# Softmax row sums of layer 0's attention: from a VectorE reduction to ScalarE's accumulated exponentials

## What was changed

The one exponential of a round becomes eight, one for each block s and group g, on 128 partitions by n elements each. Each also writes the sum of its output along the row into `row_sum`. DVE's reduction and its semaphore `summed` go; the reciprocal waits for the exponentials' semaphore, which now counts eight per round. PE waits before each transposed unit: a unit that lies in the first block for the first four of the round's exponentials, any other for all eight.

```diff
             def turn(m, part):
                 n = len(units(m))
                 half = (n + 1) // 2
-                pe.wait_ge(expd, m + 1)
                 for u in range(part * half, min(n, half + part * half)):
                     t = turns(m) + u
+                    first_block = m % NP and u < n // 2 or m % NP == 2 and u == 0
+                    pe.wait_ge(expd, 2 * GROUPS * m + (GROUPS if first_block else 2 * GROUPS))
                     if t >= 2:
                         pe.wait_ge(copied, copies_through(t - 2))
...
-            def row_sums(m):
-                b, j = place(m)
-                dve.wait_ge(expd, m + 1)
-                dve.tensor_reduce(row_sum[:, b % 2, :, 2 * j:2 * j + 2], split(prob[:, m % 2, 0, :], m), AX.X, ALU.add).then_inc(summed, 1)
-
             def invert(b):
-                dve.wait_ge(summed, NP * (b + 1))
+                dve.wait_ge(expd, 2 * GROUPS * NP * (b + 1))
                 dve.reciprocal(row_inv[:, b % 2, :, :], row_sum[:, b % 2, :, :]).then_inc(inv_ready, 1)
...
-                if exists(m - 1):
-                    row_sums(m - 1)
                 if j == 0 and 1 <= b <= B:
                     invert(b - 1)
...
             def exp(m):
                 act.wait_ge(subbed, m + 1)
-                p_ = split(prob[:, m % 2, 0, :], m)
-                act.activation(p_, p_, ACT.Exp).then_inc(expd, 1)
+                b, j = place(m)
+                n = keys(m)
+                for s in range(2):
+                    for g in range(GROUPS):
+                        p_ = prob[:, m % 2, g, s * n:(s + 1) * n]
+                        act.activation(p_, p_, ACT.Exp, accum_out=row_sum[:, b % 2, g, 2 * j + s:2 * j + s + 1]).then_inc(expd, 1)
```

More of the change, by code:

```diff
@@ L601, in rel_attention_phase @@
         inv_copied, y_ready, projd, gated, added = (sem(n) for n in ("inv_copied", "y_ready", "projd", "gated", "added"))
-        summed, inv_ready, inv_spread, inv_turned = (sem(n) for n in ("summed", "inv_ready", "inv_spread", "inv_turned"))
+        inv_ready, inv_spread, inv_turned = (sem(n) for n in ("inv_ready", "inv_spread", "inv_turned"))
         folded = sem("folded")
```

## The computation

```python
att1 = einsum('bhtd,bhsd->bhts', q, k) * scale
att2 = einsum('bhtd,tsd->bhts', q, rk)            # rk = embk[rel]
att = where(causal, att1 + att2, -inf)
att = softmax(att, axis=-1)
y1 = einsum('bhts,bhsd->bhtd', att, v)
y2 = einsum('bhts,tsd->bhtd', att, rv)            # rv = embv[rel]
y = (y1 + y2).transpose(0, 2, 1, 3).reshape(b, t, c)
return y @ Wproj + bproj
```

## The kernel as it stood

| | |
|---|---|
| time, median of 3 runs | 1327.69 us (1327.59 to 1331.83) |
| profiled execution: its own time, its span | 1327.0 us, 1325.3 us |
| busy in the span: PE, DVE, ACT, POOL | 1071.1, 888.6, 710.1, 520.6 us |
| granted TensorE clock, mean over the span | 0.932 |
| exponential, L891 | 64 instructions, 81.3 us |
| row sums, L858 | 64 instructions, 94.5 us |
| row maxima, L841; shift, L844 | 95.0 us; 95.4 us |
| copies of the transposes, L898 | 208 instructions, 118.5 us |

### Its profile

The page is one execution under the profiler, slowest core; times in us unless marked ns, Lnnn a source line. Parts: engine busy times, 40 slices in busy tenths (PEclk is TensorE's granted clock), DMA queues, the critical chain, the costliest instruction groups (busy, mean ns, idle before and its releaser), DMA issues. The chain is left out here.

```text
span 1325.3 us, 40495 instructions
## 1 busy us (share of the span) xinstructions
PE 1071.1 (81%) x16542; PEld 844.3 (64%) x16542; DVE 888.6 (67%) x1685; ACT 710.1 (54%) x1524; POOL 520.6 (39%) x595
## 2 busy tenths in 40 slices
PE   6689989998989864687887597999975679999964
PEld 4467767776777753576676354555545568888862
DVE  4589989999999868200000486899866836666655
ACT  5455545555545453443433573777655446666554
POOL 5332342342442110477776101121120048888750
PEclk9989999999999976899999797999997779999996
DMA  7522222232220020455557500000004056656657
GB/s 209 190 45 48 44 47 48 44 52 44 45 50 12 4 57 24 118 165 150 151 158 183 137 1 0 1 1 1 1 2 112 1 170 190 181 175 188 180 157 195
DMA packets 151304, 118.76 MB, mean 90 GB/s; under 512 B 37552, under 2 KB 128912, under 8 KB 150608
## 3 DMA queue, kind: packets, MB, share of 16 engines
q1 hardware_dynamic: 142032, 97.54, 28.9%
q0 software_dynamic: 9088, 18.63, 4.8%
HBM read 98.18 MB, written 21.00 MB: 90 GB/s over the span
## 5 line engine op out<-in xcount | busy, mean ns | idle before, releaser
L1904 ACT ACTIVATE act_x_m<-ps_h_x_m,fc_bias_x_m 128x256 f32<-128x256 f32 (+1 forms) x480 | 185.9, 449 | 162.1 <-PE ps_h_x_m L1862 157.1
L1862 PE MATMUL ps_h_x_m<-x_T_x_m,fc_x_m 128*128 128x256 f32 (+1 forms) x960 | 207.3, 368 | 4.4 <-issue 1.9
L898 ACT ACTIVATE probT<-ps_t 128x512 f32<-128x512 f32 (+1 forms) x208 | 118.5, 593 | 151.0 <-PE ps_t L742 149.8
L1862 PEld LDWEIGHTS ps_h_x_m<-x_T_x_m,fc_x_m 128*128 128x128 f32 x960 | 169.0, 199 | 24.4 <-issue 4.5
L2012 POOL DMA_INDIRECT x_rows_x_m<-h_dram,token_m x142 | 140.0, 986 | 108.0 <-POOLq L1569 68.5
L2022 POOL DMA_INDIRECT y_dram<-y_x_m,dest_m x142 | 140.5, 990 | 65.3 <-issue 39.1
L1881 PE MATMUL ps_o_x_m<-proj_x_m,act_x_m 128*128 128x128 f32 x1136 | 145.4, 282 | 4.5 <-DVE act_x_m L1926 4.4
L1881 PEld LDWEIGHTS ps_o_x_m<-proj_x_m,act_x_m 128*128 128x128 f32 x1136 | 137.2, 197 | 6.0 <-DVE act_x_m L1926 5.9
L1948 DVE TENSOR_TENSOR y_x_m<-ps_o_x_m,out_rows_m 128x256 f32<-128x256 f32 (+1 forms) x40 | 15.8, 395 | 176.5 <-PE ps_o_x_m L1881 172.3
L841 DVE TENSOR_REDUCE neg_max<-ps_s 128x8 f32<-128x512 f32 (+1 forms) x64 | 95.0, 1485 | 25.7 <-PE ps_s L727 24.3
L891 ACT ACTIVATE prob<-prob 128x512 f32<-128x512 f32 (+1 forms) x64 | 81.3, 1271 | 35.5 <-DVE prob L844 35.4
(11 more groups left out here) (300 smaller groups left out, 2048.2 us busy)
## 6 DMA issues: line engine op xcount, KB each, us to landing
q_spread<-q_dram SPq DMA_DIRECT2D x256, 64.0 KB
fc_x_m<-L_ffn_c_fc SPq DMA_DIRECT2D x40, 256.0 KB
proj_x_m<-L_ffn_c_proj SPq DMA_DIRECT2D x40, 256.0 KB
fc_x_m<-L_ffn_Wi SPq DMA_DIRECT2D x40, 256.0 KB
fc_x_m<-L_ffn_Wg SPq DMA_DIRECT2D x40, 256.0 KB
proj_x_m<-L_ffn_Wo SPq DMA_DIRECT2D x40, 256.0 KB
got_m<-y_dram SPq DMA_DIRECT2D x32, 256.0 KB, 5.1
h_dram<-h_rows_m SPq DMA_DIRECT2D x16, 256.0 KB, 2.3
```

Source lines behind the costliest of these rows:

```text
L898: act.activation(probT[to:to + n, store(m, ch), :, (2 * j + s) % 4, :], ps_t[row:row + n, t % 2, :].rearrange("p (g c) -> p g c", g=GROUPS ...
L1862: m = pe.matmul(ps_h[:, l, g, f % 2, 0:w], fc[:, slot, l, f * P:(f + 1) * P], x_T[:, slot % 2, 0:w], start=True, stop=True)
L1904: m = act.activation(out[:, slot % 2, f, 0:w], ps_h[:, l, g, f % 2, 0:w], ACT.Tanh if l else ACT.Gelu, scale=0.5 if l else 1.0, bias=fc_bi ...
```

## A guess before measuring

The prediction took DVE and PE to share the limit. About 1.5 us of gate delay, less a partly absorbed 0.6 credit, made plus 1.25 us per batch, times 16, plus 20 us: 1348 us, range 1316 to 1376.

## On the chip

Run time went up by 0.87%.

The changed kernel takes 1342.75 us (median of 10 runs, 1337.9 to 1346.95) against 1330.31 us for the kernel before, timed beside it (10 runs): a ratio of 1.0087, 95% interval 1.0066 to 1.0108. It is 0.9% slower, and the interval excludes 1. The profiled execution has a span of 1342.1 us.

What follows compares the result with a forecast made beforehand.

Steps and rivals of the forecast that it cites:

- The gate delays PE's `values`: On ACT, the gate behind the smallest exponential, now about 3 us instead of 0.63, makes PE wait some 1.5 us more.
- The price of an accumulated exponential: On ACT, eight fixed costs of 205 ns and reads of 80 to 200 ns add 2.1 to 3.0 us per round.
- The credit for the removed sums: On DVE, removing the 1.74 us sum ahead of the mask lets PE's fold resume earlier: 0.6 us per batch.
- Most of the sums is off the path: Of DVE's 5.9 us per batch little counts, since in three of four rounds the next maximum waits for PE's scores.
- The transposes wait for later exponentials: On PE, second blocks of the transposes wait for later exponentials; slack before the next batch takes most of it.
- The sum: Gate delay of 1.5 us less the partly absorbed 0.6 credit: plus 1.25 us per batch, times 16, plus 20 us.
- The time: Whole kernel: 1348 us, range 1316 to 1376; slower 0.66, within 0.3% 0.14, faster by over 0.3% 0.20.
- the case against: Exponentials overlap, reads cost almost nothing, gate in time, 0.6 us per batch stays: 1317 us; faster by over 0.3% 0.20.

## Looking back

### Why the prediction was right in direction and range, and where it missed

The main cause: in a batch's first round ACT executes the exponential and then, in order, the gate of an earlier batch, one ACTIVATE that reads that batch's output from `ps_y`. PE's `values`, the product of the probabilities with the values, writes `ps_y` anew and may not begin before that gate is done. One exponential of 0.63 us became eight with eight accumulator reads, 2.00 us together; the gate ends 1.38 us later, PE idles 1.03 us for it where it did not idle before, and the third round's scores begin 0.49 us later in every batch. With the gate issued ahead of those exponentials, and nothing else changed, the kernel took 1331.06 us, a ratio of 1.0009 to the kernel before, instead of 1.0087. With the eight accumulated exponentials in that first round only, it took 1340.07 us, a ratio of 1.0090. So the first round's place before the gate is enough for a loss of this size. By time, the parts are these. With the row sums taken out and one exponential kept, the kernel gained about 4 us (1325.44 us, against 1329.51 for the kernel before, timed beside it). With all eight accumulated exponentials in every round, and the gate ahead of them, it took 1331.06 us, 5.6 us more than that, by intervals that just overlap. With the gate behind them, as in the change, it took 1342.75 us, 11.7 us more again. The gate's place is the main cause; that the rest of ACT's added work is free is not shown.

Point by point (a batch is called undisturbed where PE has none of the extra idle time that the profile puts on issue; in the kernel before six of the 14 batches from the third to the last are, at 23.7 us each):

- The gate delays PE's `values`. Right, and it was the step that mattered. The size was too large: it put the eight together at about 3 us and PE's extra wait at 1.5 us. They measured 2.00 us, and `values` began 1.11 us later.
- The price of an accumulated exponential. This is the mis-sized term. It added a full fixed cost of 205 ns and a read of 80 to 200 ns each, 2.1 to 3.0 us per round. The read does last 189 ns in the records, but instructions overlap: in the first round the exponentials start 0.24 us apart, 0.05 of which is their 64 elements at 0.834 ns, so a pair adds 0.19 us and not 0.29 to 0.40. The first round's exponentials grew by 1.37 us, not by 2.1 to 3.0, and ACT rose from 12.83 to 18.38 us per batch, not to 21 to 25. The Trainium skill, "ScalarE: Activation LUTs", section "What ACT_TABLE_LOAD costs", states that an ACTIVATE with immediate scale and bias takes 186 ns plus 0.833 ns per element and that back-to-back ones overlap by about 93 ns. The trace agrees on the pitch: without the reads, eight exponentials of 64 elements took 1.27 us, so they start (1.27 - 0.252) / 7 = 0.145 us apart, 0.092 beyond the elements. Each lasts 252 ns in the records, 13 more than that rule gives.
- The credit for the removed sums, 0.6 us per batch. Its size was right in an undisturbed batch, its reason wrong. The prediction saw PE's fold idle 0.87 us and put it down to the 1.74 us row sum ahead of the mask. The row named "issue" as the releaser, not DVE, and the batch was an irregular one, 25.40 us against 23.7. The fold had begun before its idle time, so it was not waiting for the mask, which ended at 307.55 (the two rows below). In an undisturbed batch the fold does not wait, and it begins 1.52 us into the batch with the sums and without. What the sums did hold was DVE's maximum of the second round: the 2.28 us sum of the last round delayed it to 8.47 us, and the third round's scores waited 0.55 us for DVE. With the sums taken out and one exponential kept, the shortest batch fell from 23.69 to 23.09 us. The whole kernel gained only about 4 us (ratio 0.9972, 0.9947 to 0.9996).

```profile
306.28 0.43 PE L784 MATMUL ps_y<-rel_y,fold 128*32 128x128 f32 x8
306.33 1.22 DVE L851 TENSOR_TENSOR rel_y<-ps_r,own_rows 128x1024 f32<-128x1024 f32 x1
```

- Most of the sums is off the path, since in three of four rounds the next maximum waits for PE's scores. Right in substance: DVE lost 5.2 us of work per batch, and removing the sums alone shortened an undisturbed batch by 0.60. The count was off. In the undisturbed batch before, the third and fourth rounds' maxima begin 0.07 us behind their scores; the first and second are held up by DVE, and only the second's delay reached PE.
- The transposes wait for later exponentials and PE's slack takes most of it. Right in an undisturbed batch: with the gate moved, 14.9 us of such waits remained, and the shortest batch, 23.09 us, was as short as with one exponential. Over all batches the mean was 0.35 us longer than with one exponential (24.27 against 23.92); what makes that is not shown.
- The sum. 1.5 of delay, less a partly absorbed credit of 0.6, was put at 1.25 us per batch, times 16. This step missed in form as well as in size. The third round's scores begin when the later of two things is done, PE's own work after `values` or DVE's shift. Before, DVE was the later one and PE had 0.62 us of slack; after, PE is 1.11 us later, so 0.49 us are left, and the credit counts for nothing, as DVE no longer decides. The kernel with the change in the first round alone shows the same 0.49 (24.18 against 23.69) with DVE's shift as late as before. Also, the gate stands behind the first round's exponentials in 14 batches, not 16. Fourteen times 0.49 us is 7 us.
- The time. The forecast of 1348 us was 5 us too high; the measured 1342.75 is in its range, and slower was its likeliest case. That it came so near is partly luck: 1.25 us per batch was two and a half times the 0.49 of an undisturbed one, and the difference was narrowed by parts that the forecast did not name. Over the 14 batches the mean grew by 0.71 us, not 0.49; even the shortest has 0.2 us more in the third round's scores, whose last matmuls take 1.39 us where before they took 1.20. The rest lies at the stage's start. In the case against, 16 times 0.6 us from 1327.69 give 1318 us, not 1317.

What stays open is the part outside these batches. In the profiles the changed kernel ends its first batch 4.1 us later than the kernel before (88.3 against 84.2 us). Of this, 2.5 us lie ahead of the stage's first maximum, in code that the change leaves alone; the other five kernels are 0.7 to 1.6 us later there, so the kernel before is the earliest of all. The other 1.6 us go with TensorE's clock: from the start of the third round's scores to their maximum the changed kernel takes 3.77 us, the kernel before 2.12. Between 72 and 77 us it is granted at the higher level (1.00, 2.4 GHz) in the kernel before and at the lower one (0.50, 1.2 GHz) in the changed kernel (columns: stretch, its us, busy us of PE, PEld, DVE, ACT, POOL, clock, DMA share, GB/s):

```profile
72.00:77.00 5.00, 3.29 (x119) 2.36 (x112) 3.37 (x3) 1.70 (x3) 0.00 (x0) 1.00 0.38 62
...
72.00:77.00 5.00, 3.91 (x79) 3.06 (x86) 1.92 (x2) 3.52 (x18) 0.00 (x0) 0.50 0.33 52
```

The same split runs through all kernels: 0.50 in the three whose first round has accumulated exponentials, 1.00 in the other four. In those three PE stood idle 0.38 us before its first transposes, waiting for the exponentials, and in the four it did not. From the stage's first scores to the end of the first batch the four take 23.8 to 24.1 us and the three 25.5 to 26.9. Whether that short idle time holds the clock down was not tested. The kernel with the gate moved has the latest of these starts, 88.5 us, and still takes the time of the kernel before, so the start is not what the gate costs; but it is part of the 12.4 us between the two kernels compared.

### What to carry to other kernels

Before work is moved to an engine that is half idle, look at what stands behind it in that engine's queue, and whether the bounding engine waits for that: here ACT had 11 us idle per batch, and 1.4 us in the wrong place cost 11.7 us where the removed sums gave about 4. Removed work and added work act on different waits, and where both lead to the same instruction the later one counts, not their difference. So put each on the timeline of one undisturbed batch, and check first that the batch is as short as its neighbours. Price a row of small instructions by the distance of their starts, not by the sum of their durations.

### What the runs showed of the hardware

- An accumulated ACTIVATE is two instructions. The read, ACTIVATION_READ_ACCUMULATOR, lasts 189 ns in the records, but begins about 0.1 us before the exponential's record ends, and the next exponential begins about 0.1 us before the read's ends. It lengthens the pitch by 0.09 us: 0.239 us for 64 elements with it, 0.145 without. The timeline of ACT in the changed kernel shows one such pair and the next exponential:

```profile
447.67 0.25 ACT L889 ACTIVATE prob<-prob 128x64 f32<-128x64 f32 x1
447.82 0.20 ACT L889 ACTIVATION_READ_ACCUMULATOR prob<-prob 128x1 f32 x1
447.91 0.25 ACT L889 ACTIVATE prob<-prob 128x64 f32<-128x64 f32 x1
```

- A gain in an undisturbed batch is not passed on in full. With the sums removed the shortest batch fell by 0.60 us and the mean by 0.49; in the changed kernel with the gate moved the shortest fell by 0.60 below the kernel before, and the mean by 0.14 (24.41 to 24.27). The irregular batches lie at much the same places in every kernel, with idle time of PE that the profile puts on issue. That an engine with less slack hides fewer of these stalls would explain it, but no run here shows it.
